# An attention and feed-forward layer on one core: two weight tiles loaded and split six iterations later, and one high part between the copies of x1

## The chip, the cores and the metric

The kernel runs on one core of a Trainium2 chip. The metric is device time in microseconds (us), the median of three runs. A core has TensorE (PE, matrix products), VectorE (DVE), ScalarE (ACT), GpSimd (POOL) and SyncE (SP), each of which works through its own instructions in order; transfers are issued on the queues of SP (SPq) and ACT (ACTq).

## The reference, cut to what matters

```python
q, k, v = x @ Wq + bq, x @ Wk + bk, x @ Wv + bv      # x: 4 sequences of 256 tokens, width 512; 32 heads, 8 key heads
scores = q @ k.T / 4, causal mask                    # head width 16
x1 = layernorm(x + softmax(scores) @ v @ Wo + bo)
gate, up = (x1 / 128) @ w_gate.T, (x1 / 128) @ w_up.T     # 1376 inner columns
inter_q = trunc(clip(silu(gate) * up * 128, -128, 127))
down = trunc(clip(inter_q @ w_down.T * 128, -128, 127))
out = layernorm(x1 + down)
```

## The kernel before

Every product is taken in three: each fp32 operand is split into a high part (rounded to fp32r, a copy on ACT) and a low part (raw minus high, a subtraction on POOL or DVE), and TensorE adds hi x hi, hi x lo and lo x hi. The attention stage is a loop written out over `i` from 0 to 39. Its 32 steps are pipelined: iteration `i` takes the scores of step `i` and their maxima, the exponentials of step `i - 6` (`probabilities`, `scores_t`), the causal masking of step `i - 6` on POOL (`causal`), and the product of step `i - 8` with the values (`pv`). Nothing but program order and semaphores sets the order; the tables at the top of the kernel say in which iteration the side work of each engine stands.

What the change and the prediction touch:

- The row maxima. After every four steps TensorE transposes the maxima, DVE splits them (`max_rows`), and SP writes them with two small transfers into `QT` (L370). `scores_t` of the next four steps but one waits for them: the set written at `i = 28` is read at `i = 30`.
- `WEIGHTS_AT`: the iterations in which ACT issues the loads of weight tiles 0 and 1, `gate_up_raw` (512 KB, L315) and `w_down_raw` (256 KB, L316) each.
- `GU_AT`: the iterations in which ACT makes the high part of these tiles (`gate_up_hi`, L899). POOL makes the low part (`gate_up_lo`, L496) one iteration later, behind `causal` and `add_bo` of that iteration. TensorE wants both tiles only in the feed-forward part.
- `BO_AT`: the iterations in which POOL adds `bo` to a token tile of `x` (`add_bo`, L492); the last four are 35 to 38.
- The outputs of a chunk `ch` of heads: DVE inverts the sums and multiplies (`o_norm`), ACT takes the high part (`o_hi`, L887), POOL the low one (`o_lo`, L480), and TensorE's `project` needs both. Chunk 6 has its low part on POOL in iteration 39, the last of the loop; chunk 7 comes in two halves `b` behind the loop.
- Behind the loop TensorE runs `project(tt, 2)` of the token tiles 4 to 7 (which needs chunk 6), the transposes of x1 of tiles 0 to 3 (L722), `project(tt, 3)` of tiles 4 and 5 (first half of chunk 7) and of 6 and 7 (second half), and the first products of the feed-forward part. ACT there copies the transposed x1 (`x1_high`, L912), and DVE makes its low part (`low_x1`, L1137).
- DVE normalises the x1 tiles (`normalise`, L1131) and adds the residual (`add_residual`, L1122).

Of the kernel before, what the change touches and what calls it, by code (L numbers as in the profile page):

```python
# [25 lines left out]
def layer(nc, xT, x_tok, w_qkv, b_qkv, w_o, b_o, w_gate_up, w_down, out):  # L26
# [10 lines left out]
    TTH = TT // 2  # L37
# [29 lines left out]
    PART_AT = {36: ((4, 0), (5, 0)), 37: ((6, 0), (7, 0)), 38: ((4, 1), (5, 1)), 39: ((6, 1), (7, 1))}  # L67
    LOAD_WO_AT = range(18, 22)
    LOAD_X1_AT = {23: 0, 25: 1, 29: 2, 30: 3}
    WEIGHTS_AT = {27: 0, 28: 1}  # L70
    WO_AT = range(23, 27)
    BO_AT = {27: 0, 28: 1, 29: 2, 31: 3, 35: 4, 36: 5, 37: 6, 38: 7}
    GU_AT = range(32, 34)

    BOUNCED = 5

# [3 lines left out]
    def out_chunk(ch):  # L80

        return ch // 4, Q_ORDER[ch % 4]
# [18 lines left out]
    with ctx:  # L101
# [212 lines left out]
        def weights(engine, t, slot):  # L314
            engine.dma_start(gu_raw[:, slot], w_gate_up[t]).then_inc(raw_in[slot], 16)  # L315
            engine.dma_start(wd_raw[:, slot], w_down[t]).then_inc(raw_in[slot], 16)  # L316

        def down_part(n):

            if n < TT - 1:  # L320
                return n, 0, slice(0, D), ffn_bank[4 + n % 4][:, :]
            half = n - (TT - 1)
            return TT - 1, half, slice(half * D // 2, (half + 1) * D // 2), ffn_bank[(7, 3)[half]][:, 0:D // 2]

        def x1_bank(tt):

            return (bank[3], bank[4], bank[5], bank[6])[tt] if tt < TTH else project_bank(tt)
# [4 lines left out]
        def last_columns(b):  # L332

            return slice(b * T, b * T + T)
# [109 lines left out]
        def _(pool):  # L444
# [43 lines left out]
            def add_bo(tt):  # L488
                pool.wait_ge(x1_in[tt // 2], 16)
                if tt == 0:  # L490
                    pool.wait_ge(bo_in, 16)
                nc.gpsimd.tensor_tensor(x1[:, tt, :], x1[:, tt, :], bo_rows[:, :], ALU.add).then_inc(x_bo, 1)  # L492

            def gate_up_lo(t, slot):
                pool.wait_ge(gu_hi, t + 1)
                nc.gpsimd.tensor_tensor(gul[:, slot], gu_raw[:, slot], guh[:, slot].bitcast(F32),  # L496
                                        ALU.subtract).then_inc(gu_lo, 1)
# [14 lines left out]
            for i in range(STEPS + LAGV):  # L512
# [7 lines left out]
                if i in BO_AT:  # L520
                    add_bo(BO_AT[i])
                if i - 1 in GU_AT:
                    gate_up_lo(i - 1 - GU_AT[0], i - 1 - GU_AT[0])
            for b in range(2):
# [301 lines left out]
        def _(act):  # L826
# [55 lines left out]
            def o_hi(ch, cols=slice(0, HALF), count=0):  # L882
                half, c = out_chunk(ch)
                act.wait_ge(o_norm, ch + 1 + count)
                if ch == 4:
                    act.wait_ge(st_done, 3 * (HSTEPS + 2 * UNIT))
                nc.scalar.copy(oh[half][:, c, cols], o_raw[:, ch % 2, cols]).then_inc(o_hi_done, 1)  # L887
# [4 lines left out]
            def load_x1(k):  # L892
                act.dma_start(x1[:, 2 * k:2 * k + 2, :],
                              x_tok[2 * k * P:2 * (k + 1) * P, :].rearrange("(t p) d -> p t d", p=P)).then_inc(x1_in[k], 16)

            def split_gate_up(slot, free=None):
                if free is not None:
                    act.wait_ge(up_done, free)
                nc.scalar.copy(guh[:, slot], gu_raw[:, slot]).then_inc(gu_hi, 1)  # L899
# [4 lines left out]
            def deviation(first, last, var, done):  # L904
                act.wait_ge(var, last)
                nc.scalar.activation(std[:, first:last], mean_var[:, first:last, 1], ACT.Sqrt,
                                     bias=eps_col[:, 0:1]).then_inc(done, 1)

            def x1_high(tt):
                half, tok = tt // TTH, slice(tt % TTH * P, tt % TTH * P + P)  # L910
                act.wait_ge(x1_t, tt + 1)
                nc.scalar.copy(x1h[half][:, :, tok], x1_bank(tt)[:, :].rearrange("p (c q) -> p c q", c=C)).then_inc(x1_hi, 1)  # L912
# [14 lines left out]
            for i in range(STEPS + LAGV):  # L927
# [15 lines left out]
                if i in LOAD_X1_AT:  # L943
                    load_x1(LOAD_X1_AT[i])
                if i in WEIGHTS_AT:
                    weights(act, WEIGHTS_AT[i], WEIGHTS_AT[i])
                if i == STEPS + LAG2 - 1:
# [4 lines left out]
                if i in WO_AT:  # L952
                    act.wait_ge(wo_in[i - WO_AT[0]], 16)
                    nc.scalar.copy(woh[:, i - WO_AT[0], :], wo_raw[:, i - WO_AT[0], :]).then_inc(wo_hi, 1)
                if i in GU_AT:
                    act.wait_ge(raw_in[i - GU_AT[0]], 32)
                    split_gate_up(i - GU_AT[0])
            o_hi(2 * C - 1, last_columns(0), 0)
            for tt in range(TTH):
                x1_high(tt)  # L960
            o_hi(2 * C - 1, last_columns(1), 1)
            for tt in range(TTH, TT - 1):
                deviation(tt, tt + 1, var_done, std_done)
            act.wait_ge(wo_done, TT)
# [40 lines left out]
            for n in range(TT + 1):  # L1005
                tt, half, cols, src = down_part(n)
# [293 lines left out]
```

## Time and profile before

| | |
|---|---|
| median of three runs | 331.87 us (330.87 to 334.31) |
| the profiled execution's own time | 332.31 us |
| its span | 330.6 us |
| TensorE busy | 318.2 us, 96% of the span |
| mean granted TensorE clock | 0.995 |

The span is the time between the first and the last instruction of the profiled execution; its own time is 1.7 us more. Times in the rows are counted from the start of the span. A start in the rows of a timeline is followed by the duration; an idle time and what ended it stand in brackets. Rows of several instructions ("x4") run from the first start to the last end. TensorE's matmuls overlap, so its pace is the distance between starts.

### The profile page before, as it was taken

The numbers are of one execution on the slowest core, as the hardware profiler recorded it, in microseconds if no ns is written. First come the engines' busy times: TensorE is split into PE (matmuls) and PEld (weight loads), VectorE is DVE, ScalarE is ACT, GpSimd is POOL, SyncE is SP. The second block draws the span as 40 slices with busy tenths as digits, with TensorE's granted clock in tenths as the row PEclk, the third lists the DMA queues.
The fourth block names the chain that finished last, engine by engine and source line by source line (L and its number), as shares of the span: only waits on it lengthen the run. The fifth ranks groups of instructions, "written<-read, shape, count | busy, mean of one in ns | idle before, by whom it ended". The sixth has DMA issues, their size and how long they took to land.

```text
span 330.6 us, 5315 instructions
## 1 busy us (share of the span) xinstructions
PE 318.2 (96%) x1896; PEld 244.1 (74%) x1896; DVE 207.3 (63%) x386; ACT 150.0 (45%) x283; POOL 133.1 (40%) x99
## 2 busy tenths in 40 slices
PE   8999999999999969999999999999999999999991
PEld 4876766667666647777788888888888888888891
DVE  6748794765878853869987353535353535366675
ACT  5841265655776848552354523433233322143232
POOL 9767532322457965985130714431443130000000
PEclk9999999999999999999999999999999999999997
DMA  7499326033375572001031222022201000000111
GB/s 222 141 276 320 108 72 212 28 123 145 107 242 182 165 235 95 32 35 63 0 133 59 95 97 95 7 88 95 95 25 71 1 0 0 2 32 32 65 63 64
DMA packets 19278, 32.44 MB, mean 98 GB/s; under 512 B 4408, under 2 KB 6200, under 8 KB 19256
## 3 DMA queue, kind: packets, MB, share of 16 engines
q1 hardware_dynamic: 15864, 25.34, 23.1%
q10 hardware_dynamic: 3392, 6.82, 6.5%
q8 instruction: 13, 0.21, 0.2%
q14 instruction: 9, 0.07, 0.1%
HBM read 17.04 MB, written 2.18 MB: 58 GB/s over the span
## 4 chain that ended last, share of the span: by engine, by line
PE 86%; DMA 4%; SPq 4%; DVE 2%; ACT 2%; issue 1%; POOL 0%; DVEq 0%; ACTq 0%; POOLq 0%
PE bank L538 85%; SPq L291 2%; DMA QT<-max_rows 2%; DMA QT<-first_lo 2%; SPq L404 1%; PE bank L722 1%; ACT x1T_hi L912 1%; PE bank L650 1%; DVE stats L1249 0%; DVE y L1247 0%; ACT first_hi L854 0%; SPq L312 0%; DVE mag L1195 0%; DVE q_int L1244 0%; ACT sign L1010 0%
## 5 line engine op out<-in xcount | busy, mean ns | idle before, releaser
L538 PE MATMUL bank<-x1T_hi,gate_up_hi 128*128 128x512 f32 x176 | 68.7, 390 | 0.0
L538 PE MATMUL bank<-x1T_hi,gate_up_lo 128*128 128x512 f32 x176 | 68.5, 389 | 0.0
L538 PE MATMUL bank<-x1T_lo,gate_up_hi 128*128 128x512 f32 x176 | 68.5, 389 | 0.0
L872 ACT ACTIVATE probs<-bank 128x512 f32<-128x512 f32 x96 | 50.4, 598 | 28.9 <-PE bank L538 28.9
L474 POOL TENSOR_SCALAR_AFFINE_SELECT probs<-probs 128x1024 f32<-128x1024 f32 x32 | 35.9, 1123 | 45.8 <-ACT probs L872 45.8
L496 POOL TENSOR_TENSOR gate_up_lo<-gate_up_raw,gate_up_hi 128x1024 fp32r<-128x1024 f32 x11 | 27.2, 2475 | 64.6 <-ACT gate_up_hi L899 64.6
L1206 DVE TENSOR_TENSOR val<-silu_g,bank 128x512 f32<-128x512 f32 x22 | 15.1, 687 | 55.5 <-PE bank L538 54.4
L1083 DVE TENSOR_REDUCE neg_max<-bank 128x2 f32<-128x512 f32 x64 | 40.9, 679 | 0.0
L980 ACT ACTIVATE sign<-val 128x512 bf16<-128x512 f32 x22 | 13.9, 632 | 57.9 <-DVE val L1206 57.9
L538 PE MATMUL bank<-KT,QT 128*128 128x512 f32 (+1 forms) x128 | 38.7, 408 | 0.0
L538 PEld LDWEIGHTS bank<-x1T_hi,gate_up_lo 128*128 128x128 f32 x176 | 33.0, 188 | 6.9
L538 PEld LDWEIGHTS bank<-x1T_lo,gate_up_hi 128*128 128x128 f32 x176 | 33.0, 188 | 6.8
L538 PEld LDWEIGHTS bank<-x1T_hi,gate_up_hi 128*128 128x128 f32 x176 | 33.0, 188 | 6.7
L1075 DVE TENSOR_REDUCE neg_max<-bank 128x4 f32<-128x512 f32 x32 | 22.0, 689 | 22.4 <-PE bank L538 22.3
L538 PE MATMUL bank<-w_down_hi,inter_q 128*128 128x512 f32 (+1 forms) x99 | 35.3, 365 | 0.0
L538 PE MATMUL bank<-w_down_lo,inter_q 128*128 128x512 f32 (+1 forms) x99 | 35.2, 365 | 0.0
L538 PE MATMUL bank<-QT,KT 128*128 128x256 f32 (+1 forms) x128 | 29.7, 354 | 2.7 <-DMA QT<-max_rows 2.7
L538 PE MATMUL bank<-later_keys,identity_bf 128*128 128x256 bf16 (+1 forms) x96 | 30.5, 318 | 0.5 <-DMA QT<-first_lo 0.4
L538 PE MATMUL bank<-probs,v_ones 128*32 128x128 f32 (+1 forms) x512 | 27.4, 332 | 0.0
L538 PEld LDWEIGHTS bank<-QT,KT 128*128 128x128 f32 x128 | 22.1, 190 | 6.4 <-DMA QT<-max_rows 2.9
L538 PEld LDWEIGHTS bank<-KT,QT 128*128 128x128 f32 x128 | 22.7, 193 | 1.8 <-DVE neg_max L1083 0.7
L538 PEld LDWEIGHTS bank<-later_keys,identity_bf 128*128 128x128 bf16 x96 | 9.2, 96 | 17.2 <-issue 14.3
(106 smaller groups left out, 515.6 us busy)
## 6 DMA issues: line engine op xcount, KB each, us to landing
gate_up_raw<-w_gate_up SPq DMA_DIRECT2D x9, 512.0 KB, 3.3
QT<-chunk_hi SPq DMA_DIRECT2D x10, 256.0 KB
w_down_raw<-w_down SPq DMA_DIRECT2D x9, 256.0 KB, 3.6
x<-x_tok ACTq DMA_DIRECT2D x4, 512.0 KB, 3.7
out<-y SPq DMA_DIRECT2D x8, 256.0 KB, 2.0
o_raw<-o_cols SPq DMA_DIRECT2D x15, 128.0 KB
wqkv_raw<-w_qkv SPq DMA_DIRECT2D x8, 192.0 KB, 3.5
QT<-chunk_lo SPq DMA_DIRECT2D x5, 256.0 KB
```

Source lines behind the costliest of these rows:

```text
L291: engine.dma_start(KT[half][W4 * a + r:W4 * a + W4:4, a, 4 * gh:4 * gh + 4, :].bitcast(F32), src.bitcast(F32)).then_inc(k_in[gh], 16)
L404: sp.dma_start(x_raw[1][:, c, :], xT[c * P:(c + 1) * P, HALF:N]).then_inc(x2_in[c], 16)
L474: nc.gpsimd.affine_select(out=diagonal, in_=diagonal, compare_op=ALU.is_ge, fill=0.0, base=0, pattern=[[0, 2 * REP], [1, P]], channel_mult ...
L496: nc.gpsimd.tensor_tensor(gul[:, slot], gu_raw[:, slot], guh[:, slot].bitcast(F32), ALU.subtract).then_inc(gu_lo, 1)
L538: return nc.tensor.matmul(out, lhsT, rhs, start=start, stop=stop, skip_group_check=shared)
L650: last = nc.tensor.transpose(bank[7][0:UH, qt * P:(qt + 1) * P], neg_max[:, u % 2, qt, :], identity[:, :])
L722: last = nc.tensor.transpose(x1_bank(tt)[:, c * P:(c + 1) * P], x1[:, tt, c * P:(c + 1) * P], identity[:, :])
L872: nc.scalar.activation(dst, src, ACT.Exp, scale=SCALE).then_inc(exp_done, 1)
L980: nc.scalar.activation(sign[:, k % 2, :], val[:, k % 2, :], ACT.Sign).then_inc(sign_done, 1)
L1075: nc.vector.tensor_reduce(dst, bank[0][:, :].rearrange("p (c a k) -> p c a k", c=2, a=2), AX.X, ALU.max, negate=True).then_inc(max0, 1)
L1083: nc.vector.tensor_reduce(dst, bank[1 + c][:, :].rearrange("p (a k) -> p a k", a=2), AX.X, ALU.max, negate=True).then_inc(max1, 1)
L1206: nc.vector.tensor_tensor(val[:, k % 2, :], silu_g[:, k % 2, :], ffn_bank[2 * k + 1][:, :], ALU.mult).then_inc(val_done, 1)
```

## The change

Weight tiles 0 and 1 are loaded at `i = 33` and `34`, not 27 and 28; their high parts are made at 35 and 36, not 32 and 33, and so their low parts on POOL at 36 and 37, not 33 and 34. Behind the loop, the high part of the second half of chunk 7 stands between the second and the third copy of x1, not behind the fourth.

```diff
-    WEIGHTS_AT = {27: 0, 28: 1}
+    WEIGHTS_AT = {33: 0, 34: 1}
...
-    GU_AT = range(32, 34)
+    GU_AT = range(35, 37)
...
             o_hi(2 * C - 1, last_columns(0), 0)
-            for tt in range(TTH):
-                x1_high(tt)
+            x1_high(0)
+            x1_high(1)
             o_hi(2 * C - 1, last_columns(1), 1)
+            x1_high(2)
+            x1_high(3)
```

TensorE, DVE and SP have the same instructions in the same order. On GpSimd, in the iterations 33 to 39 of the attention loop, the two low parts of the weights (L496) stand among the causal masks (L474), the low parts of the outputs (L480) and the additions of bo (L492; `x_94` is the tile x1). Before:

```order
L480 TENSOR_TENSOR oT_lo<-o_raw,oT_hi 128x512
L496 TENSOR_TENSOR gate_up_lo<-gate_up_raw,gate_up_hi 128x1024
L474 AFFINE_SELECT probs<-probs 128x1024
L496 TENSOR_TENSOR gate_up_lo<-gate_up_raw,gate_up_hi 128x1024
L474 AFFINE_SELECT probs<-probs 128x1024
L480 TENSOR_TENSOR oT_lo<-o_raw,oT_hi 128x512
L492 TENSOR_TENSOR x_94<-x_94,bo_rows 128x512
L474 AFFINE_SELECT probs<-probs 128x1024
L492 TENSOR_TENSOR x_94<-x_94,bo_rows 128x512
L474 AFFINE_SELECT probs<-probs 128x1024
L492 TENSOR_TENSOR x_94<-x_94,bo_rows 128x512 x2
L480 TENSOR_TENSOR oT_lo<-o_raw,oT_hi 128x512
```

And now:

```order
L480 TENSOR_TENSOR oT_lo<-o_raw,oT_hi 128x512
L474 AFFINE_SELECT probs<-probs 128x1024 x2
L480 TENSOR_TENSOR oT_lo<-o_raw,oT_hi 128x512
L492 TENSOR_TENSOR x_94<-x_94,bo_rows 128x512
L474 AFFINE_SELECT probs<-probs 128x1024
L492 TENSOR_TENSOR x_94<-x_94,bo_rows 128x512
L496 TENSOR_TENSOR gate_up_lo<-gate_up_raw,gate_up_hi 128x1024
L474 AFFINE_SELECT probs<-probs 128x1024
L492 TENSOR_TENSOR x_94<-x_94,bo_rows 128x512
L496 TENSOR_TENSOR gate_up_lo<-gate_up_raw,gate_up_hi 128x1024
L492 TENSOR_TENSOR x_94<-x_94,bo_rows 128x512
L480 TENSOR_TENSOR oT_lo<-o_raw,oT_hi 128x512
```

Both L496 have moved down. The first now stands ahead of the last causal mask, the second ahead of the last addition, and both ahead of the last full low part of the outputs (L480, chunk 6).

On ScalarE, in the iterations 27 to 29 of the loop, the two pairs of issues (L315, L316) stand between the copies of the products (L880) and the next exponentials (L872). Before:

```order
L880 COPY o_cols<-bank 128x256
L315 DMA gate_up_raw<-w_gate_up 128x1024
L316 DMA w_down_raw<-w_down 128x512
L872 ACTIVATE probs<-bank 128x2x2x128 x3
L880 COPY o_cols<-bank 128x256
L315 DMA gate_up_raw<-w_gate_up 128x1024
L316 DMA w_down_raw<-w_down 128x512
L872 ACTIVATE probs<-bank 128x2x2x128 x3
L880 COPY o_cols<-bank 128x256
```

The same pairs now stand in the iterations 33 and 34, ahead of the high parts of chunks 4 and 5 (L887), behind both loads of the last x tiles:

```order
L880 COPY o_cols<-bank 128x256
L315 DMA gate_up_raw<-w_gate_up 128x1024
L316 DMA w_down_raw<-w_down 128x512
L887 CAST oT_hi<-o_raw 128x512
L872 ACTIVATE probs<-bank 128x2x2x128 x3
L880 COPY o_cols<-bank 128x256
L315 DMA gate_up_raw<-w_gate_up 128x1024
L316 DMA w_down_raw<-w_down 128x512
L887 CAST oT_hi<-o_raw 128x512
L872 ACTIVATE probs<-bank 128x2x2x128 x3
L880 COPY o_cols<-bank 128x256
```

On ScalarE behind the loop, as the difference of the two orders (L912 are the copies of x1, L887 the high parts of the two halves of chunk 7):

```order
 L880 COPY o_cols<-bank 128x256
 L887 CAST oT_hi<-o_raw 128x256
-L912 CAST x1T_hi<-bank 128x4x128 x4
+L912 CAST x1T_hi<-bank 128x4x128 x2
 L887 CAST oT_hi<-o_raw 128x256
+L912 CAST x1T_hi<-bank 128x4x128 x2
 L906 ACTIVATE std<-mean_var,eps_col 128x1 x3
 L902 CAST w_down_hi<-w_down_raw 128x512 x2
```

The second L887 now follows two copies, not four.

## Rows read from the trace of the kernel before

**Rows 1.** Who waited for whom: us in total, times, longest us.
```profile
PE bank L538 <- DMA QT<-max_rows: 2.7, 1, 2.7
...
PE bank L538 <- POOL oT_lo L480: 0.7, 1, 0.7
```

**Rows 2.** Timeline, issues of transfers: start us, us, queue, line, transfer.
```profile
101.03 1.13 SPq L370 DMA_DIRECT2D QT<-max_rows  x2
...
110.38 0.35 ACTq L315 DMA_DIRECT2D gate_up_raw<-w_gate_up  x1
...
112.77 1.13 SPq L370 DMA_DIRECT2D QT<-max_rows  x2
...
113.37 0.33 ACTq L315 DMA_DIRECT2D gate_up_raw<-w_gate_up  x1
```

**Rows 3.** Columns: stretch, length, busy PE, PEld, DVE, ACT, POOL, PEclk, DMA share, GB/s.
```profile
117.00:118.00 1.00, 0.32 (x2) 0.10 (x1) 0.59 (x1) 0.00 (x0) 0.58 (x1) 1.00 1.08 367
```

**Rows 4.** Timeline, TensorE at two reads of the maxima.
```profile
105.45 0.96 PE L538 MATMUL bank<-QT,KT 128*128 128x512 f32 x4
...
117.04 0.28 PE L538 MATMUL bank<-later_keys,identity_bf 128*128 128x256 bf16 x1
...
120.04 0.97 PE L538 MATMUL bank<-QT,KT 128*128 128x512 f32 x4 [2.72 <-DMA QT<-max_rows]
```

**Rows 5.** Timeline, ScalarE: a high part, exponentials, copies of x1.
```profile
131.79 1.08 ACT L899 CAST gate_up_hi<-gate_up_raw 128x1024 fp32r<-128x1024 f32 x1
...
146.03 1.57 ACT L872 ACTIVATE probs<-bank 128x512 f32<-128x512 f32 x3 [1.24 <-PE bank L538]
...
157.01 2.06 ACT L912 CAST x1T_hi<-bank 128x512 fp32r<-128x512 f32 x4 [0.29 <-PE bank L722]
```

**Rows 6.** Timeline, GpSimd: a low part earlier, then its last iterations.
```profile
133.52 2.38 POOL L496 TENSOR_TENSOR gate_up_lo<-gate_up_raw,gate_up_hi 128x1024 fp32r<-128x1024 f32 x1
...
145.65 1.29 POOL L492 TENSOR_TENSOR x<-x,bo_rows 128x512 f32<-128x512 f32 x1
147.67 1.61 POOL L474 TENSOR_SCALAR_AFFINE_SELECT probs<-probs 128x1024 f32<-128x1024 f32 x1 [0.73 <-ACT probs L872]
149.26 2.71 POOL L492 TENSOR_TENSOR x<-x,bo_rows 128x512 f32<-128x512 f32 x2
151.93 1.48 POOL L480 TENSOR_TENSOR oT_lo<-o_raw,oT_hi 128x512 fp32r<-128x512 f32 x1
...
159.44 0.73 POOL L480 TENSOR_TENSOR oT_lo<-o_raw,oT_hi 128x256 fp32r<-128x256 f32 x1 [1.92 <-ACT oT_hi L887]
```

**Rows 7.** Timeline, TensorE from the last projections into the feed-forward part.
```profile
153.56 0.47 PE L538 MATMUL bank<-wo_hi,oT_hi 128*128 128x512 f32 x1
...
156.37 1.91 PE L722 MATMUL bank<-identity,x 128*128 128x128 f32 x16
158.04 0.48 PE L538 MATMUL bank<-wo_hi,oT_hi 128*128 128x512 f32 x1
...
160.31 0.47 PE L538 MATMUL bank<-wo_hi,oT_hi 128*128 128x512 f32 x1 [0.66 <-POOL oT_lo L480]
...
161.77 0.39 PE L538 MATMUL bank<-x1T_hi,gate_up_hi 128*128 128x512 f32 x1
...
170.83 1.03 PE L722 MATMUL bank<-identity,x 128*128 128x128 f32 x8
```

**Rows 8.** Timeline, VectorE: normalising, low parts of x1, last normalising.
```profile
149.72 4.42 DVE L1131 TENSOR_SCALAR x<-x,mean_var,rstd 128x512 f32<-128x512 f32 x4
...
158.31 2.48 DVE L1137 TENSOR_TENSOR x1T_lo<-bank,x1T_hi 128x512 fp32r<-128x512 f32 x4
...
170.48 0.55 DVE L1131 TENSOR_SCALAR x<-x,mean_var,rstd 128x512 f32<-128x512 f32 x1
```

**Rows 9.** Stretches of 2 us at the end, columns as in rows 3.
```profile
324.00:326.00 2.00, 0.00 (x0) 0.00 (x0) 1.67 (x6) 0.38 (x1) 0.00 (x0) 1.00 0.35 131
...
328.00:330.00 2.00, 0.00 (x0) 0.00 (x0) 0.00 (x0) 0.00 (x0) 0.00 (x0) 0.50 0.37 135
```

## The prediction

> **What bounds the kernel now.** I read the shares of the engines first: TensorE is busy for 96% of the span, so a microsecond is won or lost only where TensorE waits, or where it is made to. Next the list of waits, for those of TensorE alone. Behind the opening stage it has two [rows 1]: 2.7 us on the small transfer that writes the maxima into `QT`, and 0.7 us on the low part of the second half of chunk 7. The change has a part at each. Then the timelines around both, and, since the diff moves work on ACT and POOL, the timelines of these two from the new places on: a wait that was not there before can only start from them.
>
> **The load of the weights, taken away from i = 27 and 28.** The maxima of steps 24 to 27 were issued at 112.77, between the weight pairs of 110.38 and 113.37, 768 KB each [rows 2]. The DMA engines were full, share 1.08 at 367 GB/s [rows 3], and `scores_t` started at 120.04 after 2.72 us of idle time, 3.0 us behind the start of the matmul ahead of it, at 117.04 [rows 4]. Since matmuls overlap by up to their own 0.28 us, the wait cost TensorE 2.7 to 2.96 us. What is late once the weights are gone? The maxima four steps earlier were issued at 101.03 and read at 105.45 [rows 2, 4], no later than 4.42 us after the issue, with a 512 KB load of x and a 256 KB write of inverse sums in flight. The same time from 112.77 gives 117.19, ahead of the end of the last matmul, 117.04 + 0.28. The x load of i = 29 and the write of the inverse sums stay, but they are what the earlier set had beside it too. Value taken: -2.9 us. Bounds: 0 (the small transfers stay as late) and -2.96.
>
> **The load at its new place.** The two issues cost ACT's queue some 0.8 us in i = 33 and again in i = 34. Queued behind them are the high parts of chunks 4 and 5, which TensorE wants in i = 36 and 38, two iterations of some 4.4 us on. The maxima of steps 28 to 31 were issued a full iteration ahead of the new loads. Nothing there, by the rows, waits: 0.
>
> **The high parts at i = 35 and 36.** One takes 1.08 us and ACT sits idle for 1.24 us ahead of the last exponentials [rows 5]; the idle time of the iteration before is longer. So they fit, the second with 0.16 us to spare, and the loads have been issued 8 us before: 0. If that cover went, the last exponentials would be late by what is over, and these are read two iterations later.
>
> **The low parts at i = 36 and 37 on POOL.** This is the dear edit. POOL's last iterations were nearly full [rows 6]: from the addition at 145.65 to the end of the low part of chunk 6 at 151.93 + 1.48 = 153.41 it idled for 0.73 us only, ahead of the last causal mask. TensorE started `project(4, 2)` at 153.56 [rows 7], 0.15 us behind that end; it was already the low part that released it. Now two subtractions of 2.38 us each stand in this chain. 2 x 2.38 = 4.76, less 0.73 of idle time that they fill, less 0.08 since POOL's instructions overlap by 0.04: +3.95 us. Further, an addition beside DVE's normalising took 1.36 (2.71 for two) against 1.29, the low part 1.48, and two more operations will now run beside it: +0.25. Sum +4.2, so the low part of chunk 6 ends at 157.6 and TensorE starts at 157.75, both on the clock of the old trace. Bounds: if nothing collides with DVE, the mask is 1.10 rather than 1.61 and the rest 0.3 shorter, +3.1; if each subtraction waits for a DVE multiplication as that mask did (0.5), +4.8. The causal mask of step 31 slips to about 151.0; its reader `pv(31)` had started at 151.14, so this is covered, and what slips beyond would be swallowed by the wait for chunk 6 anyway.
>
> How DVE and POOL get in each other's way shows in one row: four normalisings took 4.42 us beside POOL [rows 8], and of the three that ran beside POOL each ended about 0.3 us behind the end of a POOL instruction. The Trainium skill, SBUF — State Buffer, section "SBUF: two separate sides", says that the two engines share one pair of ports as an exclusive lock held for a whole instruction; the trace agrees. By that rule DVE's normalising is stretched by the longer subtractions too, by some 2.5 us, and its last two outputs end near 161.0; the sum for POOL would be +4.4 in place of +4.2. I leave it at 4.2.
>
> **The high part between the copies of x1.** Let T be the start of the transposes, 156.37 before. TensorE then ran 1.67 us of transposes, six products of `project(4, 3)` and `(5, 3)` from 158.04, and stood until the low part of 159.44 was done; it restarted at 160.31 and reached the feed-forward part at 161.77, T + 5.40 [rows 6, 7]. Now ACT starts copying at T + 0.64 and takes some 0.51 us a copy [rows 5], has the second half of chunk 7 at T + 2.1, and POOL its low part at T + 2.1 + 0.1 + 0.73 = T + 2.9. TensorE wants it at T + 1.67 + 1.45 = T + 3.1: no wait, and the feed-forward part starts at T + 3.1 + 1.4 = T + 4.5. That is -0.9 us. DVE's work for it: the third and fourth low part of x1 follow the copies, which now end at T + 3.1, and the last ends near T + 3.95, still ahead of T + 4.5. Without that cover the term would shrink by what is over. Bounds 0 and -0.9.
>
> **What is late next.** DVE goes on to the residual of the second half at T + 3.95, where it did at T + 4.42 (158.31 + 2.48 = 160.79) [rows 8], but TensorE is 0.9 us earlier. The last normalised tile was ready at 170.48 + 0.55 = 171.03 and its transposes started half way into the row of 170.83, at 171.27 [rows 7, 8]: 0.24 us to spare, and now 0.9 - 0.47 = 0.43 less. TensorE waits 0.2 us there. Bounds 0 and +0.4. The rest, 150 us of feed-forward products, is TensorE from end to end and shifts as a whole.
>
> **Sum:** -2.9 + 4.2 - 0.9 + 0.2 = +0.6 us. The profiled execution took 332.31 us, so it would take 332.9; against the median of 331.87 it is 332.5. The two waits go, but a wait of about 4 us for POOL takes their place. The case's own bounds: -2.96 + 3.1 - 0.9 = -0.8 and -2.7 + 4.8 - 0.9 + 0.4 = +1.6, so 331.1 to 333.5.
>
> **Rivals.**
>
> 1. The clock falls in the new wait. TensorE has nothing to do from about 153.6 to 157.75, longer than in any wait before. The 2.7 us wait left the clock at its upper level. At the end of the kernel TensorE is idle from 323.6 on: in 324 to 326 the clock stood at 1.00, in 328 to 330 at 0.50 [rows 9], which is 1.2 instead of 2.4 GHz. If that happens here, the first twelve products (2.8 us at 0.23 each) take twice as long until it rises again: +1.4 if half of them, +2.8 if all. Taken: +2.0, so 334.5. For it: the wait is longer than any behind which this trace shows the upper level. Against: TensorE had been busy without a break ahead of it, and its idle end is the only place where the rows show the lower level. The Trainium skill, TensorE: Matmul & The Clock Gate, section "HAM oscillation — how this bites in real kernels", has it as a rule that an idle gap that is long enough takes the array to its lower level. By that rule this rival is what one gets.
>
> 2. Slower than before, since the maxima are no earlier. The write of the inverse sums stands ahead of them on SP's own queue, and the x load of i = 29 still comes beside them. Then the -2.9 are gone and the rest stays: 332.5 + 2.9 = 335.4. It decides from a landing behind 117.3 on, and reaches 1% only with the whole of it. For it: both transfers are large. Against: the set of 101.03 had the same company and was in time [rows 2, 4].
>
> 3. Faster, since POOL is not the bound: were the low part of chunk 6 as early as now, -2.9 - 0.9 + 0.2 = -3.6 us, 328.3. It needs the two subtractions to run where POOL idles, and in program order they can't; only a part, by less collision or by waits that I have not seen before 145.65, is likely: 329.5 to 331.
>
> 4. That the change does not do what it says is ruled out: the order of ACT and POOL shows the instructions at their new places.
>
> **How the numbers follow.** My forecast 0.60; the clock 0.18; the maxima 0.10; faster in part or whole 0.12. A measurement of this kernel can tell about 1%, 3.3 us, from no change: under 328.6 is faster, over 335.2 slower. Faster by over 1% needs nearly all of rival 3: 0.05. Slower by over 1% is most of rival 2 and the upper end of rival 1: 0.12. The rest is 0.83. The range takes in my own bounds, most of the clock's case (332.5 + 2.8 = 335.3 is its end) and the likely part of rival 3: 329.6 to 335.2.
>
> **What would show it.** No wait of TensorE on `QT<-max_rows` behind 100 us (first term). POOL busy without a gap from the addition of i = 36 to the low part of chunk 6, and TensorE waiting on `oT_lo` for about 4 us ahead of `project(4, 2)` (second). Between the start of the transposes and the first feed-forward product 4.5 us, not 5.4, with no wait on the second half of chunk 7 (third). A PEclk of 1.00 in the stretches behind the wait (against rival 1). I am wrong if POOL's subtractions are not in the way of chunk 6, if the maxima still land late, or if a wait appears in the iterations 33 to 36, where the weights now load.

## The result and the profile after

| | before | changed |
|---|---|---|
| median of 16 runs each | 331.94 us | 335.93 us |
| lowest and highest | 330.55 to 334.69 | 334.33 to 336.68 |
| profiled execution, its span | 332.31, 330.6 | 334.64, 332.9 |
| mean granted clock of the profiled execution | 0.995 | 0.986 |

The ratio is 1.0108 with an interval of [1.0085, 1.0131]: slower by 1.1%, which is 3.6 us by the ratio and 4.0 us by the medians, where 332.5 us had been forecast. The profiled execution lies near the low end of the 16, so the two spans differ by 2.3 us only. The mean clock of the 16 runs of the changed kernel lies at 0.985 to 0.990 in every one.

The list of TensorE's waits from 20 to 180 us has one line left:

```profile
PE bank L538 <- POOL oT_lo L480: 4.4, 1, 4.4
```

The wait for `QT<-max_rows` of [rows 1] is gone. That of 0.7 us for the low part of the second half of chunk 7 is gone too; this one is the new wait, for chunk 6. POOL's timeline ahead of it, the answer to [rows 6]:

```profile
137.35 1.09 POOL L474 TENSOR_SCALAR_AFFINE_SELECT probs<-probs 128x1024 f32<-128x1024 f32 x1 [4.75 <-ACT probs L872]
...
141.95 1.29 POOL L492 TENSOR_TENSOR x<-x,bo_rows 128x512 f32<-128x512 f32 x1
143.19 2.40 POOL L496 TENSOR_TENSOR gate_up_lo<-gate_up_raw,gate_up_hi 128x1024 fp32r<-128x1024 f32 x1
145.53 1.55 POOL L474 TENSOR_SCALAR_AFFINE_SELECT probs<-probs 128x1024 f32<-128x1024 f32 x1
147.05 1.44 POOL L492 TENSOR_TENSOR x<-x,bo_rows 128x512 f32<-128x512 f32 x1
148.46 2.54 POOL L496 TENSOR_TENSOR gate_up_lo<-gate_up_raw,gate_up_hi 128x1024 fp32r<-128x1024 f32 x1
150.96 1.44 POOL L492 TENSOR_TENSOR x<-x,bo_rows 128x512 f32<-128x512 f32 x1
152.36 1.44 POOL L480 TENSOR_TENSOR oT_lo<-o_raw,oT_hi 128x512 fp32r<-128x512 f32 x1
...
161.50 0.74 POOL L480 TENSOR_TENSOR oT_lo<-o_raw,oT_hi 128x256 fp32r<-128x256 f32 x1 [5.45 <-ACT oT_hi L887]
```

From 137.35 to 152.36 + 1.44 = 153.80 POOL had no idle time in brackets: masks, the two low parts of the weights (2.40 and 2.54) and additions follow each other, and the low part of chunk 6 comes last. From the addition of i = 36, at 141.95, to the end of that low part it is 11.85 us; before it was 153.41 - 145.65 = 7.76 [rows 6], so the two subtractions lengthen the chain by 4.1 us. TensorE, the answer to [rows 7]:

```profile
149.19 0.40 PE L538 MATMUL bank<-wo_hi,oT_lo 128*128 128x512 f32 x1
153.95 0.77 PE L538 MATMUL bank<-wo_hi,oT_hi 128*128 128x512 f32 x1 [4.37 <-POOL oT_lo L480]
154.51 0.63 PE L538 MATMUL bank<-wo_lo,oT_hi 128*128 128x512 f32 x1
...
159.21 2.11 PE L722 MATMUL bank<-identity,x 128*128 128x128 f32 x16
161.07 0.48 PE L538 MATMUL bank<-wo_hi,oT_hi 128*128 128x512 f32 x1
...
163.95 0.39 PE L538 MATMUL bank<-x1T_hi,gate_up_hi 128*128 128x512 f32 x1
```

It started its last free product at 149.19, 4.0 us earlier than before (153.19 there; 0.7 of the 4.0 is not the change's, since the maxima four steps earlier had been issued at 100.37 and not 101.03), stood for 4.37 us, and began `project(4, 2)` 0.15 us behind POOL. Then comes what the forecast had put at 0.18: the second product starts 0.56 behind the first, and the twelve take 159.21 - 153.95 = 5.26 us, where they had taken 156.37 - 153.56 = 2.81 [rows 7]. From the transposes to the feed-forward part it is 4.74 us in place of 5.40. The stretches of 2 us tell why the products are slow (columns as in [rows 3], PEclk the last but two):

```profile
150.00:152.00 2.00, 0.00 (x0) 0.00 (x0) 2.00 (x2) 0.00 (x0) 2.00 (x2) 1.00 0.10 33
152.00:154.00 2.00, 0.05 (x1) 0.08 (x1) 2.00 (x2) 0.00 (x0) 1.80 (x2) 0.70 0.00 0
154.00:156.00 2.00, 2.00 (x5) 1.61 (x6) 1.97 (x3) 0.41 (x1) 0.68 (x1) 0.50 0.00 0
...
158.00:160.00 2.00, 2.00 (x10) 1.60 (x9) 0.00 (x0) 0.00 (x0) 0.00 (x0) 0.60 0.00 0
160.00:162.00 2.00, 2.00 (x17) 1.85 (x15) 1.34 (x3) 1.96 (x5) 0.50 (x1) 1.00 0.00 0
```

The clock stands at 1.00 in the first 2 us of the wait, at 0.70 in 152 to 154 and at 0.50, 1.2 instead of 2.4 GHz, while the products run; from 160 on it is 1.00 again. The first lines of the profile's page show nothing of this, since the slow products count as busy:

```profile
span 332.9 us, 5301 instructions
...
PE 319.9 (96%) x1882; PEld 245.7 (74%) x1896; DVE 209.8 (63%) x386; ACT 150.1 (45%) x283; POOL 133.4 (40%) x99
```

Two more readings. ScalarE ahead of POOL's unbroken stretch:

```profile
135.19 0.62 ACT L887 CAST oT_hi<-o_raw 128x512 fp32r<-128x512 f32 x1 [3.48 <-DVE o_raw L1119]
135.71 1.57 ACT L872 ACTIVATE probs<-bank 128x512 f32<-128x512 f32 x3
```

The high part of chunk 5 waited 3.48 us for VectorE and held up the exponentials behind it. The new place of the loads is not needed for that: with the loads at their old place (experiment 2) the same instruction waits 3.00 us. The late exponentials make POOL's unbroken stretch start at 137.35, only 2.8 us earlier than the same mask before (140.13), where TensorE is 4.0 earlier. Most of the difference goes into 0.86 us of idle time that POOL had ahead of the next mask: the addition at 141.95 is 3.7 us earlier than at 145.65, and the remaining 0.3 and the 4.1 of the chain make the wait of 4.4. And VectorE, against [rows 8]:

```profile
146.26 6.43 DVE L1133 TENSOR_SCALAR x<-x,mean_var,rstd 128x512 f32<-128x512 f32 x4
...
160.66 2.57 DVE L1139 TENSOR_TENSOR x1T_lo<-bank,x1T_hi 128x512 fp32r<-128x512 f32 x4 [3.73 <-ACT x1T_hi L912]
```

The four normalisings are stretched from 4.42 to 6.43 us beside POOL's longer instructions, 2.0 us where the prediction had some 2.5 by the port rule. Here this is hidden: VectorE then waited 3.73 us for ScalarE's copies of x1.

### The profile page after: what moved, and what is told of

It reads as the page before. It is cut to its first block, busy times and chain, and to the rows that moved or that the text cites. A ratio compares the mean times of both kernels' runs of the same rounds, so it can differ in the third digit from the quotient of the medians.

```text
span 332.9 us, 5301 instructions
## 1 busy us (share of the span) xinstructions
PE 319.9 (96%) x1882; PEld 245.7 (74%) x1896; DVE 209.8 (63%) x386; ACT 150.1 (45%) x283; POOL 133.4 (40%) x99
## 4 chain that ended last, share of the span: by engine, by line
PE 90%; POOL 5%; DVE 2%; ACT 1%; issue 0%; DVEq 0%; ACTq 0%; POOLq 0%
PE bank L538 88%; POOL x L492 2%; POOL gate_up_lo L496 1%; PE bank L722 1%; POOL probs L474 1%; POOL oT_lo L480 1%; PE bank L650 1%; DVE stats L1251 0%; ACT probs L872 0%; DVE y L1249 0%; DVE mag L1197 0%; PE bank L607 0%; DVE q_int L1246 0%; ACT sign L1012 0%; DVE neg_max L1077 0%
## 5 line engine op out<-in xcount | busy, mean ns | idle before, releaser
L872 ACT ACTIVATE probs<-bank 128x512 f32<-128x512 f32 x96 | 50.4, 597 | 22.7 <-PE bank L538 22.7
L474 POOL TENSOR_SCALAR_AFFINE_SELECT probs<-probs 128x1024 f32<-128x1024 f32 x32 | 35.8, 1119 | 49.0 <-ACT probs L872 49.0
L496 POOL TENSOR_TENSOR gate_up_lo<-gate_up_raw,gate_up_hi 128x1024 fp32r<-128x1024 f32 x11 | 27.4, 2491 | 64.4 <-ACT gate_up_hi L899 64.4
L538 PE MATMUL bank<-later_keys,identity_bf 128*128 128x256 bf16 (+1 forms) x82 | 25.1, 306 | 0.1
```

The lines of the kernel that those rows point to most:

```text
L474: nc.gpsimd.affine_select(out=diagonal, in_=diagonal, compare_op=ALU.is_ge, fill=0.0, base=0, pattern=[[0, 2 * REP], [1, P]], channel_mult ...
L538: return nc.tensor.matmul(out, lhsT, rhs, start=start, stop=stop, skip_group_check=shared)
L872: nc.scalar.activation(dst, src, ACT.Exp, scale=SCALE).then_inc(exp_done, 1)
```

## The experiments

All ratios are against the kernel before, run beside on the same chip; 1% is 3.3 us. The kernel before itself had a median of 332.99 us beside the control of experiment 1, the first version of experiment 5 and the loads at 26 and 27 and at 30 and 31 of experiment 6; of 331.65 beside the 9 matmuls of experiment 4, the old order of experiment 5 and the mixed loads of experiment 6; and of 331.38 beside the rest. So ratios are compared below and not times.

**1. The clock.** TensorE is kept busy in the new wait; nothing reads what it computes.

```diff
+            pe.wait_ge(exp_done, 3 * STEPS)
+            for _ in range(18):
+                mm(bank[3][:, :], identity_bf[:, :], later_keys[...], True, True, True)
             for tt in range(TTH, TT):
                 project(tt, range(2, 3))
```

> The changed kernel with 18 matmuls of constants into a free bank ahead of project(4, 2), some 3.9 us in all, so that TensorE is busy while it waits for the low part of chunk 6. Nothing reads them. Theory (the clock falls because TensorE idles there): PEclk 1.00 behind the wait, the twelve products at a pace of 0.23, and the time falls by 2.4 us to 333.5 us. Rival (the products behind the wait are slow for another reason, or the low clock was hidden by other engines): the pace stays 0.43, or it rises and the time stays at 335.9 us.

Measured: 332.83 us, ratio 1.0036 [1.0011, 1.0062], against 1.0108 of the changed kernel: 0.72% or 2.4 us come back by giving TensorE more to do. Its timeline and a stretch behind the wait:

```profile
150.87 4.06 PE L538 MATMUL bank<-later_keys,identity_bf 128*128 128x512 bf16 x18
155.41 0.47 PE L538 MATMUL bank<-wo_hi,oT_hi 128*128 128x512 f32 x1 [0.48 <-POOL oT_lo L480]
...
158.26 1.91 PE L722 MATMUL bank<-identity,x 128*128 128x128 f32 x16
...
162.75 0.39 PE L538 MATMUL bank<-x1T_hi,gate_up_hi 128*128 128x512 f32 x1
```

```profile
156.00:158.00 2.00, 2.00 (x10) 1.64 (x9) 1.97 (x3) 0.41 (x1) 0.73 (x1) 1.00 0.00 0
```

The 18 matmuls leave 0.48 us of the wait, the clock stays at 1.00, the twelve products take 158.26 - 155.41 = 2.85 us, and the feed-forward part starts 4.49 us behind the transposes. All 12 executions have a mean clock of 0.993 to 0.997, where the 16 of the changed kernel had 0.985 to 0.990. The clock's fall is shown to be caused by TensorE's idling, and priced.

The control is the same 18 matmuls in the kernel before, where there is next to no wait at this place.

> The kernel before with the same 18 matmuls of constants ahead of project(4, 2), where TensorE has no wait to fill. A control: theory (in the changed kernel they only fill a wait): here they cost their own 3.9 us less the 0.9 us by which TensorE otherwise waits for the second half of chunk 7, 334.6 us. Rival (they speed up the kernel in some other way): less than 333 us.

Measured: 336.21 us, ratio 1.0100 [1.0057, 1.0143], 3.3 us slower. The forecast's ground for the 0.9 did not hold, as TensorE still waits 0.7 us for the second half of chunk 7 in its trace. But they cost most of their own time where there is nothing to fill (four executions, interval 1.9 to 4.8 us); it is the wait and not the filler that makes the difference.

**2. The low parts late, the loads as before.**

```diff
-    GU_AT = range(32, 34)
+    GU_AT = range(35, 37)
```

> The weights are loaded at i = 27 and 28 as before, and only their high and low parts are made later, at 35 and 36; old order of the copies. It leaves the gain of the transfers out. Theory: the 2.7 us wait for the maxima stays, POOL is late by 4.2 us for chunk 6, the clock falls in that wait and the twelve products behind it take 5.2 us and not 2.8: 331.9 + 4.2 + 2.4 = 338.5 us. Rival (the loss came from the loads at their new place, which collide with the outputs of chunks 5 and 6): no more than the two subtractions' 4.2 us, 336 us or less.

Measured: 338.77 us, ratio 1.0215 [1.0180, 1.0250], 7.1 us slower. TensorE's waits:

```profile
PE bank L538 <- POOL oT_lo L480: 4.7, 2, 4.1
PE bank L538 <- DMA QT<-max_rows: 2.4, 2, 2.0
```

The new place of the loads is not the loss: with them at their old place it is larger. The wait for chunk 6 is 4.1 us here too (the other 0.6 is that for chunk 7, which the kernel before has as well), and PEclk is 0.50 in 158 to 160 behind it. The twelve products take 4.3 us in this trace, not the 5.2 of the forecast, so the clock cost it 1.5 us; it is the fastest of the six executions. With the 2.4 us of experiment 1 the two terms make 6.5 of the 7.1 us, and the rest is inside the interval.

**3. The tables without the order of the copies.**

```diff
-    WEIGHTS_AT = {27: 0, 28: 1}
+    WEIGHTS_AT = {33: 0, 34: 1}
...
-    GU_AT = range(32, 34)
+    GU_AT = range(35, 37)
```

> The change without its last part: the loads at i = 33 and 34 and the high parts at 35 and 36, and behind the loop the old order of ScalarE. Theory (the new wait for POOL is the cost, and the clock falls in it): TensorE waits some 4.4 us for the low part of chunk 6, the clock is at 0.50 behind it, and the second half of chunk 7 is waited for again, so 0.9 us more than the changed kernel, 336.8 us. Rival (the order of the copies is worth nothing, since in the changed kernel ScalarE and VectorE are late anyway): the time of the changed kernel, 335.9 us.

Measured: 336.06 us, ratio 1.0119 [1.0087, 1.0150].

```profile
PE bank L538 <- POOL oT_lo L480: 5.0, 2, 4.4
```

The second of these two waits, 0.6 us, is that for chunk 7, which the last part of the change removes. Against experiment 2 only the loads have moved, and the two intervals do not touch: 1.0215 - 1.0119 is 3.2 us, which is what later loads bring. The twelve products take 4.9 us in this trace, 2.1 more than before. Against the changed kernel (1.0108) the difference is inside the intervals.

**4. The order of the copies alone.**

> The last part of the change alone: the second high part of chunk 7 between the copies of x1, all tables as before. Theory: TensorE no longer waits 0.7 us for the low part of the second half of chunk 7, and the feed-forward part starts 0.9 us earlier after the transposes; 0.2 us of it is given back at the transposes of the last tiles: 331.2 us. Rival (VectorE's low parts of x1 become the wait): 331.9 us. No wait long enough for the clock: PEclk 1.00 in both.

Measured: 332.65 us, ratio 1.0015 [0.9984, 1.0047]. The feed-forward part starts 4.86 us behind the transposes, not 5.40 and not the 4.5 of the forecast, since ScalarE had to wait for VectorE's second half of chunk 7:

```profile
159.66 0.41 ACT L887 CAST oT_hi<-o_raw 128x256 fp32r<-128x256 f32 x1 [0.31 <-DVE o_raw L1111]
```

A wait of 0.2 us for VectorE's normalising stands at the transposes of the last tiles, and from the first feed-forward product to the end of the span it is 169.2 us where it was 168.8. So some 0.1 us of the 0.5 is left, below what the runs resolve. Its trace has something that the kernel before's has not. TensorE at the read of the maxima, and two stretches there:

```profile
119.76 1.55 PE L538 MATMUL bank<-QT,KT 128*128 128x512 f32 x4 [1.85 <-DMA QT<-max_rows]
```

```profile
118.00:120.00 2.00, 0.24 (x1) 0.24 (x2) 2.00 (x4) 0.62 (x1) 0.72 (x2) 0.98 1.06 316
120.00:122.00 2.00, 2.00 (x12) 1.22 (x15) 0.78 (x2) 1.51 (x3) 1.95 (x2) 0.50 0.38 115
```

A wait of 1.85 us, shorter than the one that [rows 4] shows without harm, and the clock is at 0.50 behind it. In the control of experiment 1 it is at 0.50 behind a wait of 1.86 us at this place, and experiment 2 waits 1.97 us at this place and keeps its clock at 1.00. So rival 1 was not a matter of the new wait alone: the same wait leaves the clock up in one execution and takes it down in another. I asked the kernel before about it with 9 matmuls of constants ahead of the scores of i = 30:

```diff
+                if i == 30:
+                    pe.wait_ge(max_lo, 7)
+                    for _ in range(9):
+                        mm(bank[7][:, :], identity_bf[:, :], later_keys[...], True, True, True)
```

> The kernel before with 9 matmuls of constants, 1.9 us, ahead of the scores that wait for the maxima at i = 30; nothing reads them. Theory (the clock falls in many executions even behind this shorter wait, and that is what spreads the times of the kernel before from 330.5 to 334.5): no mean clock under 0.992, the slow half of the executions goes, 0.996 of the kernel before. Rival (the spread has another source): the same spread and the same median, 1.000.

Measured: 331.46 us, ratio 1.0003 [0.9973, 1.0032]. None of its 12 executions had a mean clock under 0.992, of the 28 of the kernel before beside it 6 had, and these took 332.2 to 334.8 us, 2.1 us more by the median than the other 22 (333.6 against 331.5). With only 6 of 28 the median could hardly move, and it did not; it equals that of the other 22, so no cost of the filler shows. Filling the wait thus removes the low clocks, but executions of 333 to 336 us are left at clocks of 0.993 and over. The spread of this kernel has a second source, which stays open; why a short wait takes the clock down in one execution and not in another stays open too.

**5. POOL's chain, shortened.** The changed kernel with four additions of bo moved into the idle time that the low parts left.

```diff
-    BO_AT = {27: 0, 28: 1, 29: 2, 31: 3, 35: 4, 36: 5, 37: 6, 38: 7}
+    BO_AT = {27: 0, 28: 1, 29: 2, 31: 3, 32: 4, 33: 5, 34: 6, 35: 7}
```

> The changed kernel with the last four additions of bo on POOL at i = 32 to 35 in place of 35 to 38, so that they fill the idle time which the weights' low parts left, and 3.9 us go out of the chain to the low part of chunk 6. Theory (that chain and the clock behind it are the loss, and the maxima's gain is real): TensorE's wait for chunk 6 falls from 4.4 to 1 us or less, PEclk stays 1.00, no wait for the maxima: 331.7 - 2.9 - 0.4 = 328.4 us. Rival (the weights' loads and high parts at 33 to 36 cost something of their own): 330.5 us or more.

Measured: 329.94 us, ratio 0.9923 [0.9895, 0.9951]; faster than both kernels. POOL, and TensorE's waits:

```profile
143.06 2.40 POOL L496 TENSOR_TENSOR gate_up_lo<-gate_up_raw,gate_up_hi 128x1024 fp32r<-128x1024 f32 x1
145.40 1.10 POOL L474 TENSOR_SCALAR_AFFINE_SELECT probs<-probs 128x1024 f32<-128x1024 f32 x1
146.46 2.84 POOL L496 TENSOR_TENSOR gate_up_lo<-gate_up_raw,gate_up_hi 128x1024 fp32r<-128x1024 f32 x1
149.26 1.47 POOL L480 TENSOR_TENSOR oT_lo<-o_raw,oT_hi 128x512 fp32r<-128x512 f32 x1
```

```profile
PE bank L538 <- POOL oT_lo L480: 1.1, 2, 0.6
PE bank L538 <- DMA QT<-max_rows: 0.3, 1, 0.3
```

The two low parts stand where they stand in the changed kernel; only the additions between them are gone. The wait for chunk 6 is down to 0.6 us and PEclk is 1.00 in every stretch up to TensorE's idle end. What had turned the gain into a loss was the order of work on POOL, with the low clock behind the wait that it made. The forecast of 328.4 us, 0.990 of the kernel before, was not reached: 0.6 us for chunk 6 and 0.5 for the second half of chunk 7 are left. The second stands although the new order of the copies was to remove it, because ScalarE waits for VectorE:

```profile
156.20 0.41 ACT L887 CAST oT_hi<-o_raw 128x256 fp32r<-128x256 f32 x1 [0.75 <-DVE o_raw L1111]
```

Part of the 0.8% may be the clock of the kernel before: beside this version 16 of its 23 executions had a mean clock under 0.992, more than in the other two groups (6 of 23 and 6 of 28).

The same with the old order of the copies:

> The kernel with the additions of bo at 32 to 35, but with the old order of the copies of x1: what the last part of the change is worth where neither POOL's chain nor the clock hides it. Theory (it saves the wait for the second half of chunk 7, and VectorE gives half of it back at the transposes of the last tiles): 0.9929 + 0.0015 = 0.994 of the kernel before. Rival (it saves all of its 0.9 us): 0.9955; or nothing: 0.9925.

Measured: 329.68 us, ratio 0.9943 [0.9910, 0.9976]. Within the other's interval, so the times do not tell 0.6 us from nothing. The traces are nearer to nothing: from the transposes to the feed-forward part it is 5.32 us with the new order and 5.43 with the old one.

**6. Other places for the loads.** Earlier, with the low parts where the kernel before has them (`WEIGHTS_AT = {26: 0, 27: 1}`) and the new order of the copies:

> The kernel before with the loads one iteration earlier, at i = 26 and 27, everything else as before but for the order of the copies of x1. Theory (what delays the maxima are the bytes still in flight when they are issued at i = 28): the second pair now lands ahead of them and the wait shrinks to 1 us or less: 329.5 us. Rival (the maxima wait for the 256 KB of inverse sums on SP's own queue, which the loads delay wherever they are): a wait of 2 us or more stays, 331.5 us.

Measured: 330.90 us, ratio 0.9950 [0.9927, 0.9973]. The read of the maxima:

```profile
117.96 0.97 PE L538 MATMUL bank<-QT,KT 128*128 128x512 f32 x4 [1.41 <-DMA QT<-max_rows]
```

The wait halves from 2.72 to 1.41 us, between the two theories. SP's queue tells the two parts apart:

```profile
108.11 0.51 SPq L397 DMA_DIRECT2D inverse_sums<-sums  x1
112.41 0.62 SPq L399 DMA_DIRECT2D o_sum<-inverse_sums  x1
113.13 1.14 SPq L370 DMA_DIRECT2D QT<-max_rows  x2
```

SP writes the inverse sums of a chunk to DRAM (16 KB, L397) and waits for that write before it issues their way back (L399, 256 KB) and then the maxima. In the kernel before this write let it go on after 1.76 us (109.58 to 111.34), as it did within 1.81 in every other run but the next one, and the maxima were issued at once when VectorE had them; here, between the two pairs of loads (106.86 and 109.61), it took 4.30 us, and the maxima, ready at 111.92, were issued 1.2 us late. From then on they were faster: read 4.8 us behind the issue, not 7.3 as before. So fewer bytes in flight help the maxima themselves, and the delayed write takes part of it back. Then one tile early and one late, on top of experiment 5:

```diff
-    WEIGHTS_AT = {33: 0, 34: 1}
+    WEIGHTS_AT = {26: 0, 33: 1}
...
-    GU_AT = range(35, 37)
+    GU_AT = {32: 0, 35: 1}
```

> The kernel with the additions of bo at 32 to 35, in which weight tile 0 is loaded at i = 26 and split at 32 (low part at 33), and only tile 1 is late, loaded at 33 and split at 35 (low part at 36). One subtraction fewer stands in POOL's last iterations. Theory: the waits for chunk 6 (0.6 us) and for the second half of chunk 7 (0.5 us) go, the one for the maxima at i = 30 stays under 1 us: 0.990 of the kernel before. Rival (the load at 26 makes the maxima wait again, or VectorE's normalising is what comes last): 0.9925 or more.

Measured: 330.05 us, ratio 0.9950 [0.9926, 0.9975].

```profile
118.76 0.98 PE L538 MATMUL bank<-QT,KT 128*128 128x512 f32 x4 [1.76 <-DMA QT<-max_rows]
```

The rival holds: POOL's waits are gone, and one pair of loads at 26 is enough to bring 1.8 us of the maxima's back, in the same way: the write of the inverse sums took 3.95 us, and the maxima, ready at 112.4, were issued at 113.52. And between the two reads of the maxima (`WEIGHTS_AT = {30: 0, 31: 1}`, `GU_AT = range(33, 35)`, the rest as in the changed kernel):

> The changed kernel with the loads at i = 30 and 31, behind the landing of the maxima of steps 24 to 27 and ahead of those of 28 to 31, high parts at 33 and 34, low parts at 34 and 35. Theory: no wait for the maxima at i = 30, POOL's last iterations as in the kernel before but for one low part at i = 35, no wait of 4 us and no low clock: 328.5 us. Rival (the loads at 31 make the next set of maxima, issued at i = 32, late): a wait on QT<-max_rows at i = 34, 330 us or more.

Measured: 336.00 us, ratio 1.0082 [1.0052, 1.0112]. The theory falls. SP's queue, VectorE and TensorE's waits:

```profile
120.49 0.60 SPq L397 DMA_DIRECT2D inverse_sums<-sums  x1
127.21 0.67 SPq L399 DMA_DIRECT2D o_sum<-inverse_sums  x1
127.98 1.17 SPq L370 DMA_DIRECT2D QT<-max_rows  x2
```

```profile
131.15 0.69 DVE L1119 TENSOR_TENSOR o_raw<-o_raw,o_sum 128x512 f32<-128x512 f32 x1 [7.98 <-DMA o_sum<-inverse_sums]
```

```profile
PE bank L538 <- POOL oT_lo L480: 1.9, 1, 1.9
PE bank L538 <- POOL probs L474: 1.4, 2, 1.1
PE bank L538 <- DMA QT<-max_rows: 1.1, 1, 1.1
```

The write of the inverse sums of chunk 4 was issued at 120.49, between the loads of 119.68 and 122.03, and its completion let SP go on only at 127.21. SP stands on that semaphore, so the next maxima, ready at 123.2, were issued at 127.98 and came 1.1 us late, and VectorE stood for 7.98 us until the inverse sums were back. Chunks 4 to 6 are late behind it: the high parts on ScalarE, the exponentials queued behind these, the masks, and the low part of chunk 6 by 1.9 us. The rival had named the place and a smaller price.

## Why the prediction was wrong

- **The maxima, -2.9 us: right.** The wait is gone, and moving the loads is worth 3.2 us between experiments 2 and 3.
- **The loads at 33 and 34, the high parts at 35 and 36, 0: as far as seen.** Experiment 5 keeps both and is 2.6 us faster than the kernel before. ScalarE's wait of 3.5 us for VectorE in i = 34 is there with the loads at their old place too (3.0 us).
- **POOL's chain, +4.2 us: right.** The chain grew by 4.1 us, POOL busy without a gap, TensorE waiting 4.37 us for `oT_lo` ahead of `project(4, 2)`, 4.1 and 4.4 in experiments 2 and 3.
- **The order of the copies, -0.9 and +0.2: a second miss, of size.** The full 0.9 shows where VectorE is early enough against TensorE and the clock is up (5.40 to 4.49 us in experiment 1, where TensorE came late). The sum took it that ScalarE has the second half of chunk 7 by T + 2.1, and left out VectorE, which makes that half. In experiments 4 and 5 ScalarE waits for it, 0.31 us in experiment 4 (5.40 to 4.86) and 0.75 in experiment 5 (5.43 to 5.32). With what the rest gives back, some 0.1 us or nothing is left there, and the whole times of experiments 4 and 5 do not resolve it.
- **The clock: this step failed.** The sum has no term for it: the forecast took it as likeliest that a wait of some 4 us leaves the clock at its upper level, with 0.60 against 0.18 for the fall. It fell to 0.50 in the profiled execution, and the mean clock was at 0.990 or under in all 16; the loss is 2.4 us by experiment 1. What had misled me was one row, a wait of 2.72 us without a fall [rows 4], read as if it told what such a wait does; experiment 4 has a fall behind 1.85 us, and [rows 9] had shown the lower level at TensorE's idle end. The rule of the Trainium skill, TensorE: Matmul & The Clock Gate, section "HAM oscillation — how this bites in real kernels", by which an idle gap that is long enough takes the array down, spoke against the forecast, and the trace after agrees with it: 0.50 behind 4.37 us.
- **Its size in rival 1: 2.4 us, not 2.0.** In the profiled execution all twelve products ran at the lower level (+2.45 us), and the transposes in part; in the traces of experiments 3 and 2 the twelve lost 2.1 and 1.5 us.

With the clock held up (experiment 1) the changed kernel is at 1.0036, +1.2 us with an interval of 0.4 to 2.1, and the sum of the forecast, which has no clock, was +0.6. With the clock, and nothing for the order of the copies, -3.2 + 4.4 + 2.4 is +3.6 us against the 3.6 to 4.0 measured. The range ended at 335.2, under the measured 335.93, since rival 1's 334.5 took 2.0 for the clock and counted on 0.7 from an order of copies that brought less.

## What to carry to other kernels

Work that is moved off a transfer's way has to be followed on every engine that it passes: here its low part, two instructions of 2.4 us, landed in the one stretch in which POOL had no time left and TensorE stood behind its last result. Where a change leaves TensorE a wait of some microseconds, cost it as the wait and a slow start behind it, since the first products may run at half pace. When such an edit loses, look for the filler between the moved instructions that can go first: moving four additions made a version 0.8% faster than the kernel before (0.6% with the old order of the copies) out of one 1.1% slower. And where an engine waits for a small write before it issues more, a large load beside that write can delay all that stands behind it.

## What the runs showed of the hardware

- The granted clock fell to 0.50 behind idle times of TensorE of 4.4 us (all 16 executions of the changed kernel, to go by their mean clock) and of 1.85 and 1.86 us (one execution each), and stayed at 1.00 behind one of 2.72 us and one of 1.97 us. Filling the wait of 4.4 us with matmuls that nothing reads kept it at 1.00 and saved 2.4 us.
- A 16 KB write of inverse sums to DRAM let SP go on 1.4 to 3.3 us after its issue in the kernel before, and 6.7 us after it among 1.5 MB of weight loads and 0.5 MB of x. Without weight loads, but with 0.5 MB of x beside it, it took up to 4.6 us in other runs. The write of one chunk that took 1.8 us in 11 runs took 4.0 and 4.3 us in the two in which a pair of weight loads (0.75 MB) had been issued 1.3 to 1.5 us ahead of it. What stood behind it in SP's program had to wait for it.
- Four normalisings on VectorE took 4.42 us beside POOL instructions of 1.3 us and 6.43 us beside such of 2.5 us. This agrees with the exclusive port pair of SBUF — State Buffer, "SBUF: two separate sides", in the Trainium skill.
